# Attention and gated feed-forward on one core: the second step's first four heads in the first step's tail, GpSimd rounds half of the weights, early weights read once, scores in four banks

### What is the reference?

```python
def cross_attention(query, key, value):            # 16 heads of 32, causal, 256 x 256 scores
    scores = einsum('bhqd,bhkd->bhqk', q, k) * 32 ** -0.5
    scores = where(key_index > query_index, -inf, scores)
    return softmax(scores) @ v

x = x + cross_attention(layernorm(x), ctx, ctx)    # x, ctx: 16 x 256 x 512, float32
y = layernorm(x)
x = x + (silu(y @ w_gate.T) * (y @ w_up.T)) @ w_down.T   # hidden size 2048
```

### What does the change do?

FIRST's list runs on to tick 35, and from tick 32 each of its ticks is followed by a tick of SECOND's heads 0 to 3, which then begins its own list at tick 4. SECOND's 480 products go 15 a tick (ticks 4 to 35) where they went 13 a tick (ticks 0 to 36). The odd pieces of the weights are rounded by GpSimd, not VectorE. The pieces that the first three lo pieces need are read last, so that their raw bytes are still in the buffers, and are not read again; lo pieces 0 and 1 are made at tick 32, the first of w_down at tick 35. Scores of FIRST go into four PSUM banks by head instead of one. FIRST's norm and turn of its two tiles stand in ticks 34 and 35 and use the down banks. The transposes and splits of y get semaphores of their own.

```diff
-MM_TICK = {4: 15, 2: 13}
+MM_TICK = {4: 15, 2: 15}
+OVERLAP = 4
+TAIL_FIRST = Tail({(34, 1): (2, 3)}, {(34, 1): 1}, {(34, 2): 2, (35, 0): 3}, {(35, 0): 2, (35, 1): 3},
+                  {(35, 0): 2, (35, 2): 3})
-LO_MADE = (34, 2)
+GU_LO_MADE, DN_LO_MADE, LO_KEPT = (32, 1), (35, 2), 34
+def ticks_of(step):
+    if step is FIRST:
+        return range(HEADS, H_PAIR + OVERLAP)
+    return range(OVERLAP if step is SECOND else 0, TICKS)
...
+        first_y_ps = (None, None, *down_ps)
+        first_score_ps = (gate_ps, up_ps, *down_ps)
...
+        made_early = {18: 0, 19: h_tiles, W_BUFFERS * 4 - 1: 1}
+        others = [n for n in range(pieces) if n not in made_early.values()]
+        order_read = [made_early[n] if n in made_early else others.pop(0) for n in range(pieces)]
...
                     sp.wait_ge(w_hi_done[1], pieces // 2)
-                    load_gu(0)
-                    load_dn(0)
-                    load_gu(1)
...
+            def first_scores(i, t):
+                g, j = t // 4, t % 4
+                pe.wait_ge(turn_lo_done, fills(i, g) + 1)
+                if heads(i, t) >= 4:
+                    pe.wait_ge(masked, 2 * heads(i, t) - 6)
+                rows = slice(HD * j, HD * (j + 1))
+                parts = split_into(i, g)
+                for tile in range(2):
+                    for n, (q, k) in enumerate(((0, 2), (0, 3), (1, 2))):
+                        mm = pe.matmul(first_score_ps[j][:, tile * 2 * P:(tile + 1) * 2 * P],
+                                       parts[rows, q, tile * P:(tile + 1) * P], parts[rows, k, :],
+                                       start=n == 0, stop=n == 2)
...
-            def weights_hi(n):
-                dve.wait_ge(w_loaded[n % W_BUFFERS], 16 * (n // W_BUFFERS) + 16)
-                dve.tensor_copy(hi_weights(n), w_buffers[n % W_BUFFERS]).then_inc(w_hi_done[1], 1)
+            def weights_hi(n):
+                pool.wait_ge(w_loaded[n % W_BUFFERS], 16 * (n // W_BUFFERS) + 16)
+                pool.tensor_copy(hi_weights(n), w_buffers[n % W_BUFFERS]).then_inc(w_hi_done[1], 1)
...
             def run(i, step):
+                for t in ticks_of(step):
                     for part in range(3):
+                        at(i, t, part, step)
+                        if step is FIRST and t >= H_PAIR:
+                            at(1, t - H_PAIR, part, SECOND)
```

More of the change, by code:

```diff
@@ L74, with tail @@
 VALUES_3 = {(t + 2, 0): which for (t, _), which in VALUES_1.items()}
[L77 to L83, removed]
+Tail = namedtuple("Tail", "stats moments norm turned split")
+TAIL = Tail({(21, 0): (0,), (21, 1): (1,), (34, 1): (2,), (34, 2): (3,)}, {(22, 0): 0, (34, 2): 1},
+            {(30, 1): 0, (32, 1): 1, (35, 0): 2, (35, 2): 3}, {(31, 0): 0, (33, 0): 1, (35, 2): 2, (36, 1): 3},
+            {(36, 2): 0, (37, 0): 1, (37, 1): 2, (37, 2): 3})
+TAIL_SECOND = TAIL._replace(split={(34, 1): 0, (35, 0): 1, (36, 0): 2, (36, 1): 3})
+TAIL_FIRST = Tail({(34, 1): (2, 3)}, {(34, 1): 1}, {(34, 2): 2, (35, 0): 3}, {(35, 0): 2, (35, 1): 3},
+                  {(35, 0): 2, (35, 2): 3})
+def tail(step):
+    return TAIL_FIRST if step is FIRST else TAIL_SECOND if step is SECOND else TAIL
 W_BUFFERS = 6
@@ L134, in part_of @@
         m = MM_TICK[len(tiles)]
-        t = min(n // m, TICKS - 1)
-        return t, min((n - m * t) // (m // 3), 2)
+        start = ticks_of(SECOND)[0] if tiles == SECOND.fed else 0
+        t = min(n // m, TICKS - 1 - start)
+        return t + start, min((n - m * t) // (m // 3), 2)
     ends = {(): {}}
@@ L317, in filled_at @@
             return None if g is None or direct(i, g) else g
[L319 to L331, removed]
         def y_split_at(t, part, step):
-            tile = (Y_SPLIT_SECOND if step is SECOND else Y_SPLIT).get((t, part))
+            tile = tail(step).split.get((t, part))
             return tile if tile in step.y_tiles else None
@@ L348, in gates_ended, with y_bank @@
             return [a for kind, a, _ in ends[step.fed].get(before, []) if kind == "gate"]
+        def y_bank(tile, step):
+            return (first_y_ps if step is FIRST else y_ps)[tile]
         def attended(i):
@@ L528, in attention @@
             def attention(i, t, step):
+                if t == 3 and step not in (FIRST, LAST):
+                    load_x(i, step)
                 if t - 1 in step.heads and not on_pe(step):
@@ L584, in _ @@
             load_x(0, FIRST)
-            for t in range(FIRST.heads[0], TICKS):
+            for t in ticks_of(FIRST):
                 attention(0, t, FIRST)
@@ L590, in _ @@
                     sp.wait_ge(w_hi_done[1], pieces // 2)
-                    load_gu(0)
-                    load_dn(0)
-                    load_gu(1)
-            for n in range(2):
-                keep_gu_lo(n)
-                load_gu(n + 2)
+                if t >= H_PAIR:
+                    attention(1, t - H_PAIR, SECOND)
+                if t == LO_KEPT:
+                    for n in range(2):
+                        keep_gu_lo(n)
+                        load_gu(n + 2)
             keep_dn_lo(0)
@@ L600, in run @@
             def run(i, step):
[L601 to L604, removed]
+                for t in ticks_of(step):
                     attention(i, t, step)
[L607 to L610, removed]
+                    feed_forward(i, t - 1, step)
+                feed_forward(i, TICKS - 1, step)
                 store(i, step)
@@ L627, in turn_qk @@
                     pe.wait_ge(ctx_loaded, 16 * batch(i, g // 4) + 16)
[L628 to L634, removed]
+                if fills(i, g):
+                    pe.wait_ge(turn_lo_done, fills(i, g))
+                if g == 1 and i > 1:
+                    pe.wait_ge(y_lo_done, tokens(i - 1, 0) + 1)
                 c = (g % 4) * P
@@ L640, in turn_qk @@
                 mm.then_inc(turned, 1)
-            def scores(i, t):
[L643 to L662, removed]
+            def first_scores(i, t):
[10 more added lines that the diff above has]
+                                       start=n == 0, stop=n == 2)
+                mm.then_inc(scores_done, 1)
+            def scores(i, t):
+                pe.wait_ge(stack_loaded[t // 4 % 2][t % 4], stack_count(i, t // 4))
+                pe.wait_ge(masked, 2 * heads(i, t))
+                if t == 0 and i > 1:
+                    pe.wait_ge(y_lo_done, tokens(i - 1, 1) + 1)
                 s = stacks[0:3 * HD, t // 4 % 2, t % 4]
@@ L764, in product, with at @@
                     mm.then_inc((gate_done, up_done)[u], 1)
+            def at(i, t, part, step):
+                if part == 0 and t in step.heads:
+                    if step is FIRST:
+                        first_scores(i, t)
+                    else:
+                        scores(i, t)
+                if part == 0 and fill_at(t, step) is not None:
+                    turn_qk(i, fill_at(t, step))
+                if part == 1 and on_pe(step) and t - LAG_T in step.heads:
+                    turn_probs(i, t - LAG_T)
+                if part == 1 and t - LAG_V in step.heads:
+                    values(i, t - LAG_V)
+                if tail(step).turned.get((t, part)) in step.y_tiles:
+                    turn_y(i, tail(step).turned[t, part], step)
+                if step.fed and (t, part) == (ticks_of(step)[0], 0):
+                    pe.wait_ge(y_lo_done, tokens(i - 1, 1 if step is LAST else T_PAIR - 1) + 1)
+                if step.fed:
+                    for n in range(len(orders[step.fed])):
+                        if part_of(step.fed, n) == (t, part):
+                            product(i, n, step)
@@ L766, in run @@
             def run(i, step):
-                for t in range(FIRST.heads[0] if step is FIRST else 0, TICKS):
+                for t in ticks_of(step):
                     for part in range(3):
[L769 to L785, removed]
+                        at(i, t, part, step)
+                        if step is FIRST and t >= H_PAIR:
+                            at(1, t - H_PAIR, part, SECOND)
@@ L859, in mask_scores @@
                 dve.sem_inc(dve_passed, 1)
+                scored = first_score_ps[t % 4] if step is FIRST else score_ps
                 for tile, (lo, hi, m) in enumerate(((0, P, P), (P, 3 * P, 0))):
-                    dve.tensor_tensor_reduce(probs[:, t % 2, lo:hi], score_ps[:, tile * 2 * P:tile * 2 * P + hi - lo],
+                    dve.tensor_tensor_reduce(probs[:, t % 2, lo:hi], scored[:, tile * 2 * P:tile * 2 * P + hi - lo],
                                              mask[:, m:], -SCALE, -NEG, ALU.add, ALU.min,
@@ L933, in add_down, with at @@
                                   ).then_inc(down_free, 1)
-            def weights_hi(n):
-                dve.wait_ge(w_loaded[n % W_BUFFERS], 16 * (n // W_BUFFERS) + 16)
-                dve.tensor_copy(hi_weights(n), w_buffers[n % W_BUFFERS]).then_inc(w_hi_done[1], 1)
+            def at(i, t, part, step):
+                if part == 0 and t in step.heads:
```

(105 more changed lines are left out.)

140 lines of the change are left out of this document (23 added, 117 removed).

### Where does the old version spend its time?

The page is one execution under the profiler, slowest core; times in us unless marked ns, Lnnn a source line. Parts: engine busy times, 40 slices in busy tenths (PEclk is TensorE's granted clock), DMA queues, the critical chain, the costliest instruction groups (busy, mean ns, idle before and its releaser), DMA issues.

```text
span 1379.0 us, 23336 instructions
## 1 busy us (share of the span) xinstructions
PE 1323.3 (96%) x7632; PEld 1084.9 (79%) x7632; DVE 906.1 (66%) x2494; ACT 584.3 (42%) x1229; POOL 406.0 (29%) x385
## 2 busy tenths in 40 slices
PE   6878879999999999999999999999999999999998
PEld 5667768888778778878778787887778887778898
DVE  5666785777667776777657776767667776653433
ACT  5544534544255434544254543455245542531111
POOL 2166652233123222323222232232222331221111
PEclk9999999999999999999999999999999999999999
DMA  7778858878597867869488775878589774852353
GB/s 272 239 232 278 282 187 219 219 166 193 153 232 180 190 167 189 205 157 218 127 223 211 184 181 153 224 174 200 137 203 218 168 197 147 194 136 92 103 204 137
DMA packets 272006, 261.62 MB, mean 190 GB/s; under 512 B 183312, under 2 KB 214032, under 8 KB 271888
## 3 DMA queue, kind: packets, MB, share of 16 engines
q1 hardware_dynamic: 243472, 223.94, 62.1%
q10 hardware_dynamic: 28416, 36.20, 9.7%
HBM read 150.99 MB, written 20.97 MB: 125 GB/s over the span
## 4 chain that ended last, share of the span: by engine, by line
PE 84%; DVE 5%; DMA 3%; issue 3%; POOL 2%; ACTq 1%; ACT 1%; SPq 0%; DVEq 0%; POOLq 0%
PE up_ps L760 24%; PE down_ps L739 23%; PE gate_ps L760 23%; PE pv_ps L694 5%; PE score_ps L665 4%; PE turn_ps L638 2%; DMA stacks<-split 2%; PE score_ps L659 1%; ACTq L410 1%; PE pt_ps L676 1%; POOL gu_lo L1177 1%; DVE x_pairs L932 1%; DMA x_in<-x_dram 1%; DVE y_in L848 1%; DVE x_in L822 0%
## 5 line engine op out<-in xcount | busy, mean ns | idle before, releaser
L1171 POOL TENSOR_TENSOR h_lo<-h_full,h_hi 128x512 fp32r<-128x512 f32 (+1 forms) x144 | 171.7, 1193 | 527.1 <-ACT h_hi L1089 526.9
L1013 ACT ACTIVATE probs<-probs,neg_max 128x128 f32<-128x128 f32 (+1 forms) x512 | 208.8, 449 | 178.2 <-DVE neg_max L862 173.2
L1089 ACT ACTIVATE h_hi<-h_full 128x512 fp32r<-128x512 f32 (+1 forms) x144 | 84.2, 585 | 343.2 <-DVE h_full L922 342.7
L932 DVE TENSOR_TENSOR x_pairs<-x_pairs,down_ps 128x512 f32<-128x512 f32 x249 | 170.0, 684 | 78.5 <-PE down_ps L739 77.7
L862 DVE CUSTOM_DVE_ANT_0 probs<-score_ps,mask 128x128 f32<-128x128 f32 (+1 forms) x512 | 162.1, 354 | 89.0 <-PE score_ps L665 79.8
L760 PE MATMUL up_ps<-yt_hi,gu_lo 128*128 128x512 f32 (+1 forms) x576 | 219.2, 381 | 0.0
L760 PE MATMUL gate_ps<-yt_hi,gu_lo 128*128 128x512 f32 (+1 forms) x576 | 218.2, 379 | 0.0
L760 PE MATMUL gate_ps<-yt_hi,gu_hi 128*128 128x512 f32 (+1 forms) x576 | 215.9, 375 | 1.8 <-POOL gu_lo L1177 0.7
L760 PE MATMUL up_ps<-yt_hi,gu_hi 128*128 128x512 f32 (+1 forms) x576 | 213.8, 371 | 0.0
L760 PE MATMUL gate_ps<-yt_lo,gu_hi 128*128 128x512 f32 (+1 forms) x576 | 213.5, 371 | 0.0
L760 PE MATMUL up_ps<-yt_lo,gu_hi 128*128 128x512 f32 (+1 forms) x576 | 213.3, 370 | 0.0
(11 more groups left out here) (93 smaller groups left out, 1977.1 us busy)
## 6 DMA issues: line engine op xcount, KB each, us to landing
gu_lo<-gu_lo_dram SPq DMA_DIRECT2D x128, 512.0 KB, 4.5
dn_lo<-dn_lo_dram SPq DMA_DIRECT2D x64, 512.0 KB, 3.9
stacks<-split SPq DMA_DIRECT2D x360, 64.0 KB, 2.7
stacks<-split ACTq DMA_DIRECT2D x360, 64.0 KB, 3.2
x_in<-x_dram SPq DMA_DIRECT2D x16, 512.0 KB, 4.2
ctx_in<-ctx_dram SPq DMA_DIRECT2D x16, 512.0 KB, 5.8
gu_lo_dram<-gu_lo SPq DMA_DIRECT2D x16, 512.0 KB, 3.3
out_dram<-x_pairs SPq DMA_DIRECT2D x32, 256.0 KB, 4.5
```

The costliest lines, as they stand in the source:

```text
L932: dve.tensor_tensor(x, x, down_bank(k, tile, step)[:], ALU.add).then_inc(down_free, 1)
L1013: act.activation(p, p, ACT.Exp, bias=neg_max[:, t % 2, tile:tile + 1], scale=-1.0).then_inc(exp_done, 1)
L1089: act.activation(h_hi[:, j % per, columns(step)], h_full[:, j % 2, columns(step)], ACT.Copy).then_inc(h_hi_done, 1)
L1171: pool.tensor_tensor(h_lo[:, j % per, columns(step)], h_full[:, j % 2, columns(step)], h_hi[:, j % per, columns(step)].bitcast(F32), ALU.s ...
```

### How fast was the old version?

| what | value |
| --- | --- |
| median of the runs | 1380.76 us |
| profiled execution, its span | 1380.88 us, 1379.0 us |
| PE busy | 1323.3 us (96%) |
| DVE / ACT / POOL busy | 906.1 (66%) / 584.3 (42%) / 406.0 us (29%) |
| DMA traffic | 261.62 MB, mean 190 GB/s |
| chain that ended last | PE 84%, DVE 5%, DMA 3%, issue 3%, POOL 2% |

### Did it help?

Run time went down by 0.66%.

The changed kernel takes 1372.28 us, the median of 4 runs (1369.78 to 1374.59), against 1381.15 us before (4 runs, 1380.42 to 1382.83; the 1380.76 us above is the median of the first three). The ratio is 0.9934, with a 95% interval of 0.9912 to 0.9955: it is faster by 8.9 us by the medians, and by 6 to 12 us by the interval.

What follows compares the result with a forecast made beforehand. Nearly all of the span was taken as bound by TensorE, with gains possible only before 211 us. The terms -1 - 1.5 + 2 - 6.5 = -7 us gave 1373.5 us, expected between 1364 and 1381 us.

Steps and rivals of the forecast that it cites:

- The second step: SECOND, 79.46 to 210.74 us: four ticks fewer win 13.8 us, their 52 products give back 7.3 us, leaving -6.5 us.
- The first step's tail: FIRST's tail: four heads between its steps cost TensorE about 2 us each, most fits into idle 11 us; charged +2 us.
- The first norm: In FIRST's tail: with lo pieces made earlier, the norm of 2.55 us should be about 1.5 us shorter.
- The first step's heads: FIRST's heads, paced by TensorE: casts off VectorE and four score banks remove part of 1.9 us of gaps; -1 us.
- The rival on record: SECOND, paced by lo pieces, transfers and GpSimd, stays 131 us; heads lengthen FIRST's tail about 4 us; 1385 us; slower 0.08.

### Why was the prediction right, and where its terms were off?

The forecast was 1373.5 us, a gain of 7 us (its terms, taken from 1380.76 us, give 1373.8); measured were 1372.28 us and a gain of 8.9 us (6 to 12). The main cause of the gain is the overlap: four heads of the second step moved to where TensorE idled, so that the second step has 34 ticks instead of 38. With the overlap alone undone the kernel took 1378.1 us (ratio 0.9979 to the kernel before, against 0.9934 with it), and with the overlap alone added to the kernel before it took 1376.5 us (0.9967). That is 4.6 to 6 us by the middles; the other parts together bring 2.9 us. The new places of the first step's norm and turn stand in both of these kernels and were never undone, so they count with the overlap in the one and with the other parts in the other.

**The second step, forecast -6.5 us.** The forecast took four ticks of 3.45 us and gave back 7.3 us for their 52 products. By its own mark, the last split of y (the normed rows that feed the next step), the second step went from 131.3 to 126.9 us, 4.4 us less; the next step's first product came another 1.1 us closer, since the second step's last products no longer run beyond that split. That makes 5.4 us in the two profiled executions. The tick grew from 3.45 to 3.73 us, by 0.28 us, where the products alone would have added 7.3 / 34 = 0.21 us. Another way to price it is by TensorE's work: TensorE was equally dense before and after (85.6 and 85.9 us busy in the 100 us from 85 to 185 us, 713 and 709 multiplications), and 3.7 us of its work have left. A head takes 0.82 us of it (0.24 for two score multiplications, 0.58 from the start of its transposes to the product behind it) and a turn of queries and keys 0.44 us. At 86% busy that is 4.3 us, and with the 1.1 us at the end 5.4 us. Which pricing is the better one is not shown. The second step with 38 ticks lasted 132.4 and 129.2 us in two executions, and with 34 ticks 126.95, 125.9 and 121.5 us in three: it always became shorter, by 6.0 us from mean to mean (5.0 us by the forecast's own mark, between 4.3 and 6.5), but single pairs lie between 2.3 and 10.9 us. In the execution of 121.5 us TensorE was 89.2 us busy in the same 100 us.

**The first step's tail, forecast +2 us for the heads.** Measured +2.2 us: the second step's first product starts at 76.96 us without the overlap and 79.20 us with it. It starts at 77.14 and 79.53 us when the second step's later reads of raw weights (9.4 MB) are left out in both. The heads' work sits in a stretch, 60 to 85 us, where TensorE was busy 13.6 of 25 us and is now busy 16.6 us. The forecast's net for the overlap, -6.5 + 2 = -4.5 us, is what the overlap alone measured, 4.6 us (3.2 to 5.9 us by its interval). All its terms ahead of the second step sum to -0.5 us, and the profiled executions show -0.3 us (79.46 to 79.20 us).

**The first norm, forecast -1.5 us.** It went from 2.55 to 1.35 us, but not for the reason given. A lo piece is the rest that rounding leaves of 512 KB of weights, and GpSimd makes it by a subtraction. Making the lo pieces of the gate and up weights earlier did not shorten it: with everything in place but the overlap it still took 2.55 us, now beside the lo piece of w_down, and with the overlap alone it took 1.35 us, since a subtraction of the second step's values, of 1.13 us, then stood before the lo piece in GpSimd's list. GpSimd beside the first norm, in the kernel before and in the changed one:

```profile
71.77 2.34 POOL L1177 TENSOR_TENSOR gu_lo<-gu_raw,gu_hi 128x1024 fp32r<-128x1024 f32 x1
```

```profile
71.00 1.13 POOL L1181 TENSOR_TENSOR v_rest<-ctx_in,v_parts 128x512 f32<-128x512 f32 x1
72.10 2.53 POOL L1205 TENSOR_TENSOR dn_lo<-dn_raw,dn_hi 128x1024 fp32r<-128x1024 f32 x1
```

So this term came close to its size by a cause that the forecast did not have. What the other parts gave the tail without the overlap is statistics of y that start 1.8 us earlier (1.3 us of it in the last head) and a second norm of 0.55 instead of 1.28 us, which runs undisturbed since the lo pieces are done earlier: first product 2.5 us earlier.

In the trace a norm beside a GpSimd subtraction ends 0.28 to 0.30 us after it: the first norm of the kernel before, 2.55 us, began 0.07 us after a subtraction of 2.34 us and ended 0.28 us after it; the changed kernel's, 1.35 us, ended 0.29 us after the one of 1.13 us. The same norm with GpSimd idle took 0.55 us. The Trainium skill, page "SBUF — State Buffer", section "SBUF: two separate sides", says that VectorE and GpSimd share a port pair that the one that starts first holds for a whole instruction while the other blocks; on VectorE's side it says so of operations in a two-port mode or with two SBUF inputs. The trace agrees that the norm waits for GpSimd; no run shows which mode the norm ran in, nor which part of its 0.55 us it had done before the wait.

**The first step's heads, forecast -1 us.** The last head's scores start 1.06 us earlier (58.82 to 57.76 us). With the rounding back on VectorE they start at 58.36 us, so about 0.6 us of it is GpSimd's rounding and the rest belongs to the banks or the reading order, which were not told apart. On the whole kernel the rounding's place cannot be seen (0.9931 with it on VectorE and 0.9934 with it on GpSimd).

**Luck in the sum.** The forecast came within 1.2 us of the measured time, and some of that is luck: the norm's term had the wrong cause, the second step's term was too large by its own mark (6.5 against 4.4 us in the profiled pair, 5.0 us between the means), and what made up for it, the 1.1 us at the second step's end and the 0.7 us behind it, had no term.

**The rival on record**, that the second step is paced by transfers and lo pieces so that its length stays whole while the heads lengthen the tail, giving 1385 us, had its premise half right and its conclusion wrong. Leaving out 9.4 MB of the second step's raw reads made the changed kernel 4.4 us faster (1367.8 against 1372.28 us). In the profiled executions the second step fell from 126.95 to 118.5 us, TensorE's busy share rising from 86% to 93%; but with the reads in, it took 121.5 us in one execution, so part of that is the difference between executions. Transfers stretch its ticks without fixing its length: with those reads left out in both kernels the overlap was worth 3.7 us by the ratios (0.9930 and 0.9903; 0 to 7.5 us), not more than with them.

**What stays open.** Of the overlap's 4.6 to 6 us, the two profiled executions before and after the whole change explain 5.4 - 2.2 = 3.2 us, and the means of all executions 6.0 - 2.2 = 3.8 us; the rest is within the intervals and has no row. The profiled pair that differs by the overlap alone shows no gain up to the next step's first product (206.19 us without it, 206.15 us with it), since the one execution lay 3.1 us under its median and the other 2.3 us over. So the overlap's gain is shown by the times of whole executions, and where in the second step it arises only by the means. The terms as seen in the profiled executions (-0.3 before the second step, -5.4 in it, -0.7 behind it) give 6.4 of the 8.9 us; that execution lies 2.3 us over its median. How the 8.9 us divide to better than a few microseconds is not shown. Nor is which of reading once, early lo pieces, four banks and the new places of norm and turn gives most of the 2.9 us.

### What carries over to other kernels?

Where one stage leaves the busiest engine idle in its tail and the next keeps that engine nearly full, moving work across the seam pays what the work costs in the full stage less what it delays in the tail: four heads were worth 4.6 to 6 us in all, with the full stage's first product 2.2 us later. Price it both by the ticks saved less their products (here 6.5 us) and by the work moved over the busy share (here 4.3 us): up to the last split of y the means lie 5.0 us apart, between the two, and neither is shown to be the better. Look at the length of a stage in more than one execution before you explain a few microseconds of it; here it differed by 5 us with the same list. And undo each part alone before crediting it: the shortened norm looked like the effect of making the lo pieces earlier and came from the overlap.

### What did the runs show of the hardware?

The granted clock's column and the distance of products can disagree. In the changed kernel TensorE was idle from 67.0 to 72.5 us, and the windows after that show a granted clock of 0.50, the lower level of 1.2 GHz (columns as in the windows above):

```profile
72.00:76.00 4.00, 2.58 (x11) 2.29 (x12) 3.25 (x8) 0.60 (x1) 2.63 (x2) 0.50 0.85 324
76.00:80.00 4.00, 3.44 (x19) 2.97 (x18) 1.97 (x8) 2.67 (x6) 0.97 (x1) 0.50 1.02 366
```

Its products of 256 columns then start 0.21 us apart (79.58, 79.79, 80.01 us). In the kernel before they start 0.21 us apart as well (79.84, 80.05, 80.26 us), though its windows say 1.00:

```profile
76.00:80.00 4.00, 2.94 (x12) 2.54 (x13) 2.73 (x8) 1.43 (x4) 3.09 (x2) 1.00 0.99 316
80.00:84.00 4.00, 4.00 (x23) 4.00 (x22) 1.44 (x6) 1.03 (x3) 0.00 (x0) 1.00 0.98 384
```

In both they are 0.12 us apart later in the step. The same holds for the heads of the first step: their three transposes take 0.85 us where the window of 11.65 to 60 us says 1.00 throughout, and 0.49 us late in the second step (the row at 191.05 us).

```profile
24.98 0.85 PE L676 MATMUL pt_ps<-ident,probs 128*128 128x128 f32 x3
```

The Trainium skill, page "TensorE: Matmul & The Clock Gate", section "Seeing it yourself", warns that clock events in a trace have been seen to be unreliable; these rows agree for the granted clock's column, and here it is the distance between equal multiplications that shows the level.
